# A graph layer on one core: a shorter last group, PSUM operands, and row fetches by ScalarE too

## The chip, the cores and the metric

One core of one Trainium2 chip runs the kernel. The metric is the device time of one execution in microseconds. Three runs before the change took 2103.76 to 2105.94 us, median 2105.41.

## The reference

6250 nodes carry 128 features (`x`, f32). 206250 edges (`src`, `dst`, sorted by `dst`) carry 128 attributes each. Two layers follow one another:

```python
msg  = relu(x[src] + edge_attr @ We.T + be)               # 206250 x 128
aggr = segment_sum(msg, dst, 6250)
h = (1 + eps) * x + aggr
h = relu(batchnorm(h @ W1.T + b1)) @ W2.T + b2
h = relu(layernorm(h) * ln_g + ln_b + x)
x = layernorm(x + h)                                      # end of layer 0
agg2 = segment_sum((x[src]) @ W, dst, 6250)
x = layernorm(x + agg2 + x @ W_self)                      # end of layer 1
```

## The kernel before

**Groups and steps.** The edges are cut into 202 groups (G) of 1024 (GE): 128 partitions by eight tiles (J = 8), in two halves (h = 0, 1) of four tiles (JH). The last group overlaps the one before it and a mask takes the doubled edges out. One loop, written out on every engine, works one group per step g.

**A step.** SP loads the edge attributes of the group after the next (L589). GpSimd gathers the rows `x[src]` of a tile, one indirect DMA per tile (L774), into one of four buffers `xg` (XB = 4); from group 6 on out of `x_plus_be`, which holds x + be. Before group g it waits for the products of group g-4 (L783). TensorE transposes the attributes of group g+1 (L1514), ScalarE copies them out of PSUM (L858), TensorE projects them with We (L1524). VectorE adds projection and gathered rows per half (L1245); for this it waits for the gather to land. ScalarE applies relu per half (L869). TensorE multiplies with a one-hot matrix of the edges' destinations, eight products of each half (`segments`, L1536); ScalarE copies the result (L864), TensorE folds it (L1545) and VectorE adds it to the accumulator `acc` (L1224).

**The second layer as counts.** The second sum over edges is done as a product with a matrix of edge counts. In steps 7 to 129 VectorE makes one-hot tables (`one_hots`, L1263 and L1265) from keys, TensorE multiplies them (`count`, L1581), and ScalarE casts each block out of PSUM (`evacuate`, L888) and stores 784 KB per two count groups (L891). A step has one or two count groups, 1.6 on average, four blocks each, spread over four places of the step. The keys come from 13 gathers of records (L807), which GpSimd does ahead of group 3 (WIN_AFTER = 3) once their indices are ready (L1123). From step 40 on blocks of the product with the counts (L1647) are strewn in, and the node network of 17 chunks is strewn in in 18 stages each (`stage`); stage 9 holds the layer norm's gain and shift (L1321, L1325).

**Row groups.** In every 14th group from 25 on GpSimd leaves out the last tile. SP fetches its 128 rows one by one: it loads eight row numbers into registers and issues one DMA of 512 bytes per row (L668), ten rows in a step, in 13 of the 14 steps ahead; VectorE adds them from `fetched` (L1242).

**Order.** Every engine's order is written out. ScalarE's in a step is: `double` (L877), halves of group g-1 (L864), casts, attributes of g+1 half 0, casts, node stages, half 1, casts (third part), relu of half 0, casts (fourth part), node stages, relu of half 1, node stages. TensorE's is: counts, blocks, transposes, counts, stages, blocks, transposes, counts, blocks, project half 0, fold, counts, stages, project half 1, stages, blocks, products of group g, the first half of which waits for relu 0 and the second for relu 1.

Of the kernel before, what the change touches and what calls it, by code (L numbers as in the profile page):

```python
# [13 lines left out]
P = 128  # L14
# [4 lines left out]
GE = P * J  # L19
W = 64  # L20
# [6 lines left out]
WIN_AFTER = 3  # L27
# [4 lines left out]
ROW_BATCH = 8  # L32

# [26 lines left out]
class Plan:  # L60
# [3 lines left out]
    def __init__(self, N, E):  # L64
# [15 lines left out]
        self.row_groups = list(range(ROW_FIRST, self.G - 1, ROW_TURN))  # L80
        self.counts_at()
# [20 lines left out]
    def gathered(self, g):  # L102

        return J - (g in self.row_groups)
# [4 lines left out]
    def row_steps(self):  # L109

        per = -(-P // (ROW_TURN - 1))
        rows, loads = {}, {}
        for k, g in enumerate(self.row_groups):
            at = g - 1 - ROW_TURN
# [119 lines left out]
def program(nc, x, src, dst, ea, eps, We, be, W1, b1, bn_g, bn_b, bn_rm, bn_rv, W2, b2, ln_g, ln_b,  # L234
# [5 lines left out]
    DUP = G * GE - E  # L240
    NPAD = 13 * WW
# [24 lines left out]
    with ctx:  # L266
# [54 lines left out]
        fold = sb("fold", [P, W])  # L321
        fetched = [sb(f"fetched{b}", [P, D]) for b in range(2)]
# [13 lines left out]
        keep1 = sb("keep1", [P, J])  # L336
        relm = sb("relm", [P, 2, J])
# [43 lines left out]

        s_const = sem("s_const")
        s_cw = sem("s_cw")
# [34 lines left out]
        s_row = [sem(f"s_row{b}") for b in range(2)]  # L418
        s_T = sem("s_T")
# [64 lines left out]
        def offset(g):  # L484
            return min(g * GE, E - GE)

# [28 lines left out]
        def arrived(k):  # L515
            return 16 * (k // 2 + 1) + 16 * (k == NCH - 1)
# [3 lines left out]
        PREP = 7 + 4 * 3  # L520
# [51 lines left out]
        def _(sp):  # L572
            def indices(k):
# [6 lines left out]
                if k == NCH - 1:  # L580
                    last = place(G - 1)
                    sp.dma_start(src_all[:, last, :], edges(src, E - GE)).then_inc(d_src[k % 2], 16)
                    sp.dma_start(dst_all[:, last, :], edges(dst, E - GE)).then_inc(d_dst[k % 2], 16)

            def attributes(g):
# [3 lines left out]
                sp.dma_start(ea_sb[b][:, :, :].rearrange("p j d -> p (j d)"), attrs(offset(g))).then_inc(s_ea[b], 16)  # L589
# [5 lines left out]
            sp.dma_start(bases[0:1, G - 1:G], dst[E - GE:E - GE + 1].rearrange("(o e) -> o e", o=1)).then_inc(e_bs, 16)  # L595
# [13 lines left out]
            sp.wait_ge(e_pl, 3)  # L609
# [61 lines left out]
            rows_at, row_loads = plan.row_steps()  # L671
# [6 lines left out]
            for g in range(STEPS):  # L678
# [14 lines left out]
                if g in row_loads:  # L693
                    row_indices(row_loads[g])
                if g in rows_at:
                    fetch_rows(*rows_at[g])
# [28 lines left out]
            sp.wait_ge(s_T, 2 * G)  # L725
# [36 lines left out]
        def _(pool):  # L762
# [7 lines left out]
                      allow_small_or_imprecise_dtypes=True).then_inc(s_ioc, 1)  # L770

            def gather(table, index, rows_, signal, tiles=J):
                for j in range(tiles):
# [13 lines left out]
            def constants():  # L787
                pool.iota(binid[:, :], [[P, BT]], base=0, channel_multiplier=1,
                          allow_small_or_imprecise_dtypes=True).then_inc(s_ioc, 1)
                pool.iota(iota_l[:, :], [[1, P]], base=0, channel_multiplier=0,  # L790
                          allow_small_or_imprecise_dtypes=True).then_inc(s_ioc, 1)
                pool.iota(iota_r[:, :], [[1, KEYS]], base=1, channel_multiplier=0,
                          allow_small_or_imprecise_dtypes=True).then_inc(s_ioc, 1)
# [3 lines left out]
                                   pattern=[[1, J]], channel_multiplier=J).then_inc(s_ioc, 1)  # L797

# [37 lines left out]
        def _(act):  # L836
# [98 lines left out]

            attributes(0, 0)
            attributes(0, 1)
            act.wait_ge(e_pl, 5)
            nc.scalar.copy(rec[:, :, 0, :], t1_i.rearrange("p (k e) -> p k e", k=RB)).then_inc(e_cp, 1)
            nc.scalar.copy(rec[:, :, 2, :], t2_i.rearrange("p (k e) -> p k e", k=RB)).then_inc(e_cp, 1)  # L940
            for g in range(STEPS):
# [20 lines left out]
                if g + 1 < G:  # L962
                    attributes(g + 1, 1)
                some(2)
                if g < G:
# [4 lines left out]
                if g < G:  # L970
# [3 lines left out]
                if g == 4:  # L974
# [4 lines left out]
                    nc.scalar.activation(bn_t[:, 1:2], bn_t[:, 0:1], ACT.Sqrt).then_inc(s_bn, 1)  # L979
                if g == CSTART - 2:  # L980
# [50 lines left out]
        def _(dve):  # L1031
# [40 lines left out]
            def one_hot(g):  # L1072
# [6 lines left out]
                where = rel[:, place(g), :]  # L1079
                if g == G - 1:  # L1080
                    where = masked(where, s_mask)
                nc.vector.tensor_tensor(hot[g % 2][:, :, :], where.unsqueeze(2).broadcast_to([P, J, W]),  # L1082
                                        tab_w.unsqueeze(1).broadcast_to([P, J, W]),
                                        ALU.is_equal).then_inc(s_hot, 1)

            def masked(where, signal):
                nc.vector.tensor_mul(relm[:, 0, :], where, keep[:, :]).then_inc(signal, 1)
                dve.wait_ge(signal, 1)
                nc.vector.tensor_add(relm[:, 1, :], relm[:, 0, :], keep1[:, :]).then_inc(signal, 1)
                dve.wait_ge(signal, 2)  # L1090
                return relm[:, 1, :]
# [6 lines left out]
            nc.vector.tensor_scalar(t2_i, dr_i, BD - 1, None, ALU.bitwise_and).then_inc(e_pl, 1)  # L1098
            dve.wait_ge(e_pl, 2)
            nc.vector.scalar_tensor_tensor(out=rec[:, :, 1, :], in0=t1_i.rearrange("p (k e) -> p k e", k=RB), scalar=1.0,  # L1100
                                           in1=t2_i.rearrange("p (k e) -> p k e", k=RB), op0=ALU.add,
                                           op1=ALU.add).then_inc(e_pl, 1)
# [708 lines left out]
```

## Time and profile before

| | before |
|---|---|
| median of three runs | 2105.41 us |
| profiled execution | 2111.32 us |
| its span | 2109.6 us |
| busy: TensorE, VectorE | 81%, 60% |
| busy: ScalarE, GpSimd | 45%, 73% |
| gathers by GpSimd, mean of one | 1555 + 48, 954 ns |

The span is from the first to the last instruction of one profiled execution. A share is busy time over the span. In the lists of waits the idle time in front of an instruction is put down to what ended it; "issue" is a pause that nothing in the profile explains. In the chain of waits each piece released the next.

### The profile page before, as it was taken

How to read it: one execution, taken by the hardware profiler on the slowest of the kernel's cores; microseconds unless marked ns; L12 is line 12 of the kernel's file. 1: busy time of each engine (PE TensorE's matmuls, PEld its weight loads, DVE VectorE, ACT ScalarE, POOL GpSimd, SP SyncE). 2: the span in 40 equal slices, each digit the busy share in tenths (PEclk: the TensorE clock that was granted, in tenths of full speed). 3: DMA queues.
4: the chain of work that ended last, by engine and by line, in shares of the span. 5: the costliest groups of instructions: out<-in, count | busy, mean ns of one | idle time of the engine just before them, and what ended most of it. 6: DMA issues, size and time to landing. Idle time of an engine off the chain costs nothing.

```text
span 2109.6 us, 44351 instructions
## 1 busy us (share of the span) xinstructions
PE 1705.4 (81%) x14357; PEld 1338.4 (63%) x14357; DVE 1261.1 (60%) x1982; ACT 959.1 (45%) x2107; POOL 1548.6 (73%) x1629
## 2 busy tenths in 40 slices
PE   5578787788877888879888888899879987878787
PEld 4466666666765666667666767666566655555554
DVE  6658776777686676786676777443233333333457
ACT  2256565555555555655555556433233222222323
POOL 6777777777777777777777777777777777777760
PEclk9789899999999999999999999999999999999988
DMA  7546556555655556666666756777657666666675
GB/s 224 179 132 201 181 188 198 166 184 181 208 188 176 180 179 215 199 202 205 207 195 201 236 192 202 224 204 220 197 150 205 185 188 187 160 174 170 174 172 140
DMA packets 386876, 399.16 MB, mean 189 GB/s; under 512 B 180158, under 2 KB 321082, under 8 KB 386002
## 3 DMA queue, kind: packets, MB, share of 16 engines
q1 hardware_dynamic: 318386, 209.33, 34.6%
q0 software_dynamic: 52128, 107.71, 19.1%
q10 hardware_dynamic: 16128, 79.21, 9.6%
q8 instruction: 120, 1.97, 0.4%
q14 instruction: 114, 0.93, 0.1%
HBM read 306.55 MB, written 89.55 MB: 188 GB/s over the span
## 4 chain that ended last, share of the span: by engine, by line
POOL 52%; issue 19%; PE 14%; DVE 11%; DMA 2%; DVEq 0%; ACT 0%; SPq 0%; ACTq 0%; POOLq 0%
POOL xg L774 52%; PE psD L1647 4%; DVE lr L1265 4%; PE psC L1581 3%; PE psM L1524 3%; DVE lr L1263 2%; PE psT L1514 2%; DMA xg<-x_plus_be,src_all 1%; DVE acc L1279 1%; PE psC L1647 1%; DVE hot L1082 1%; DVE parts_r L1116 1%; DMA ea<-in_edge_attr 1%; POOL lr L807 1%; PE psT L1536 1%
## 5 line engine op out<-in xcount | busy, mean ns | idle before, releaser
L774 POOL DMA_INDIRECT xg<-x_plus_be,src_all x1555 | 1483.9, 954 | 474.4 <-issue 471.0
L1524 PE MATMUL psM<-WeT,eaT 128*128 128x128 f32 x3232 | 482.8, 297 | 150.5 <-DVE xg L1245 146.5
L1524 PEld LDWEIGHTS psM<-WeT,eaT 128*128 128x128 f32 x3232 | 436.2, 208 | 184.9 <-issue 161.1
L888 ACT CAST cb_r<-psC 128x392 f16<-128x392 f32 x784 | 356.6, 494 | 245.0 <-PE psC L1581 240.7
L1581 PE MATMUL psC<-lr 128*128 128x196 f16 x3136 | 365.4, 255 | 122.8 <-DVE lr L1265 119.9
L1245 DVE TENSOR_TENSOR xg<-psM,xg 128x512 f32<-128x512 f32 x391 | 251.5, 683 | 337.8 <-DMA xg<-x_plus_be,src_all 337.3
L858 ACT COPY eaT<-psT 128x512 f32<-128x512 f32 x404 | 237.2, 587 | 334.2 <-PE psT L1514 325.9
L1581 PEld LDWEIGHTS psC<-lr 128*128 128x128 f16 x3136 | 274.7, 102 | 169.4 <-DVE lr L1265 157.1
L1265 DVE TENSOR_TENSOR lr<-psI,keyd 128x3136 f16<-128x3136 f16 x196 | 348.7, 1779 | 0.0
L869 ACT ACTIVATE xg<-xg 128x512 f32<-128x512 f32 x404 | 253.0, 635 | 152.2 <-DVE xg L1245 125.9
L1224 DVE TENSOR_TENSOR acc<-acc,psT 128x64 f32 x202 | 44.8, 222 | 442.0 <-PE psT L1545 432.2
L1514 PE MATMUL psT<-ident,ea 128*128 128x128 f32 x1616 | 257.9, 284 | 42.5 <-ACT eaT L858 17.5
L1647 PE MATMUL psD<-pn,parts_r 128*128 128x512 f16 (+1 forms) x1014 | 259.4, 379 | 29.6 <-DVE acc L1277 13.4
L1514 PEld LDWEIGHTS psT<-ident,ea 128*128 128x128 f32 x1616 | 198.6, 146 | 111.9 <-ACT eaT L858 37.9
L1536 PE MATMUL psT<-xg,hot 128*64 128x128 f32 x3232 | 237.4, 285 | 9.2 <-ACT xg L869 3.4
L1263 DVE TENSOR_TENSOR lr<-psI,keyd 128x2048 f16<-128x2048 f16 x196 | 238.1, 1215 | 0.0
L1536 PEld LDWEIGHTS psT<-xg,hot 128*64 128x64 f32 x3232 | 176.6, 139 | 69.2 <-issue 36.8
L1647 PE MATMUL psC<-pn,parts_r 128*128 128x512 f16 (+2 forms) x879 | 207.0, 367 | 12.1 <-DVE acc L1279 7.7
L864 ACT COPY half_sums<-psT 128x128 f32<-128x128 f32 x202 | 53.7, 266 | 301.2 <-PE psT L1536 289.2
L1647 PEld LDWEIGHTS psD<-pn,parts_r 128*128 128x128 bf16 x1014 | 94.5, 99 | 98.9 <-DVE acc L1277 14.9
L1082 DVE TENSOR_TENSOR hot<-dst_all,psI 128x512 f32<-128x512 f32 x201 | 136.6, 680 | 0.2 <-issue 0.2
L1647 PEld LDWEIGHTS psC<-pn,parts_r 128*128 128x128 bf16 (+1 forms) x879 | 80.2, 99 | 84.2 <-issue 12.4
(179 smaller groups left out, 847.4 us busy)
## 6 DMA issues: line engine op xcount, KB each, us to landing
ea<-in_edge_attr SPq DMA_DIRECT2D x202, 512.0 KB
counts<-cb_r ACTq DMA_DIRECT2D x98, 784.0 KB
pn<-counts SPq DMA_DIRECT2D x108, 512.0 KB
fetched<-x_plus_be SPq DMA_DIRECT2D x1664, 0.5 KB
xg<-x_plus_be,src_all POOLq DMA_INDIRECT x1555
pn<-counts SPq DMA_DIRECT2D x72, 256.0 KB
pn<-in_x SPq DMA_DIRECT2D x2, 1536.0 KB, 13.4
x_plus_be<-pn SPq DMA_DIRECT2D x2, 1536.0 KB
```

The lines of the kernel that those rows point to most:

```text
L774: pool.indirect_dma_start(rows_[:, j, :], None, table, bass.IndirectOffsetOnAxis(ap=index[:, j:j + 1], axis=0)).then_inc(signal, 16)
L858: nc.scalar.copy(eaT[h][:, :, :], psT[:, :].rearrange("p (j e) -> p j e", j=JH)).then_inc(s_eaT, 1)
L869: nc.scalar.activation(m, m, ACT.Relu).then_inc(s_msg, 1)
L888: nc.scalar.copy(to, psC[q % 2][:, 0:2 * KEYS].rearrange("p (b t d) -> p b t d", b=2, d=BD)).then_inc(c_ev, 1)
L1245: nc.vector.tensor_add(m, part_M, m).then_inc(s_pre, 1)
L1263: nc.vector.tensor_tensor(Lh[b].rearrange("p t (c u) -> p t c u", u=DUPW), table(tab_l, P), spread(0, P), ALU.is_equal)
L1265: nc.vector.tensor_tensor(Rh[b].rearrange("p t (c u) -> p t c u", u=DUPW), table(tab_r, KEYS), spread(1, KEYS), ALU.is_equal).then_inc(c_h ...
L1514: ins = nc.tensor.transpose(psT[:, j * P:(j + 1) * P], ea_sb[b][:, h * JH + j, :], ident[:, :])
L1524: ins = nc.tensor.matmul(psM[h][:, j * D:(j + 1) * D], eaT[h][:, j, :], WeT[:, :], start=True, stop=True)
L1536: ins = nc.tensor.matmul(psT[q:q + W, 0:D], hot[g % 2][:, j, :], xg[g % XB][:, j, :], start=j < 2, stop=j >= J - 2, skip_group_check=True)
L1581: ins = nc.tensor.matmul(psC[q % 2][:, i * KEYS:(i + 1) * KEYS], Lh[b][:, m, :], Rh[b][:, m, :], start=t == 0, stop=t == TW - 1)
L1647: ins = nc.tensor.matmul(bank_of[r][:, 0:m * PD].rearrange("p (g f) -> p g f", f=PD), a, pc[:, :, k, :], start=st_, stop=sp_)
```

## The change

1. Eight groups (32, 54, ... 186; ACT_FIRST 32, ACT_TURN 22) leave their last tile to ScalarE. It fetches the 128 rows as SP does, seven in a step over 19 steps, with its own registers and its own two buffers. Its fetches stand between the third part of the casts and relu of half 0. SP loads their row numbers.
2. The last group has 512 edges (LE), four tiles, one half. All waits on halves count HALVES = 2G - 1.
3. WIN_AFTER = 4: the window gathers come after group 3.
4. On VectorE the destination's low bits (L1098) go to PSUM in four pieces and are read from there (L1100 in four pieces). The layer norm's gain and shift are copied to PSUM once, in step 8, and read from there (L1321, L1325).
5. The 13 copies `slow` of L1142 are made by ScalarE in four copies at the end of step 4; TensorE and VectorE wait for them by `w_slow`.
6. Three iotas of GpSimd move ahead of group 0's gathers, and a second mask is made behind them.

```diff
-WIN_AFTER = 3
+WIN_AFTER = 4
+ACT_TURN = 22
+ACT_FIRST = 32
...
     def gathered(self, g):
-        return J - (g in self.row_groups)
+        return JH if g == self.G - 1 else J - (g in self.row_groups) - (g in self.act_groups)
...
+        lows = [(psC[0][:, 0:512].bitcast(I32), 0, 512), (psC[1][:, 0:512].bitcast(I32), 512, 1024),
+                (psN[:, 0:512].bitcast(I32), 1024, 1536), (psI[:, 226:354].bitcast(I32), 1536, ROWE)]
...
@@ ScalarE
+            def fetch_rows(k, a, b):
+                if a == 0:
+                    act.wait_ge(a_ix[k % 2], ring(k, 2))
+                    if k >= 2:
+                        act.wait_ge(s_pre, 2 * plan.act_groups[k - 2] + H)
+                for p in range(a, b):
+                    if p % ROW_BATCH == 0:
+                        i = p // ROW_BATCH
+                        _, row_now["at"] = nc.values_load_multi_w_load_instructions(
+                            act_ix[k % 2][i:i + 1, :], engines=[mybir.EngineType.Activation], ...
+                    act.dma_start(act_fetched[k % 2][p:p + 1, :],
+                                  xb_dram[bass.ds(row_now["at"][p % ROW_BATCH], 1), :]).then_inc(a_row[k % 2], 16)
...
                 some(2)
+                if g in rows_at:
+                    fetch_rows(*rows_at[g])
                 if g < G:
                     relu(g, 0)
...
+                if g == 4:
+                    act.wait_ge(w_g, 16 * BT)
+                    for i in range(0, BT, 4):
+                        m = min(BT, i + 4) - i
+                        nc.scalar.copy(slow[:, i:i + m, :].rearrange("p i (k e) -> p i k e", k=WB), ...
@@ VectorE
-            nc.vector.tensor_scalar(t2_i, dr_i, BD - 1, None, ALU.bitwise_and).then_inc(e_pl, 1)
+            for low, a, b in lows:
+                nc.vector.tensor_scalar(low, dr_i[:, a:b], BD - 1, None, ALU.bitwise_and).then_inc(e_pl, 1)
...
-                for i in range(BT):
-                    nc.vector.tensor_copy(slow[:, i, :].rearrange("p (k e) -> p k e", k=WB),
-                                          wr[:, i, :, 0, :]).then_inc(w_key, 1)
...
-                                              rows[0:r, 1, :].unsqueeze(1).broadcast_to([r, n_, D])))
+                                              ln_gain[0:r, :].unsqueeze(1).broadcast_to([r, n_, D])))
```

## Rows read from the trace of the kernel before

**Rows 1.** the page: span, busy time, chain that ended last, a group

```profile
span 2109.6 us, 44351 instructions
...
PE 1705.4 (81%) x14357; PEld 1338.4 (63%) x14357; DVE 1261.1 (60%) x1982; ACT 959.1 (45%) x2107; POOL 1548.6 (73%) x1629
...
POOL 52%; issue 19%; PE 14%; DVE 11%; DMA 2%; DVEq 0%; ACT 0%; SPq 0%; ACTq 0%; POOLq 0%
...
L774 POOL DMA_INDIRECT xg<-x_plus_be,src_all x1555 | 1483.9, 954 | 474.4 <-issue 471.0
```

**Rows 2.** waits of GpSimd: engine, line, releaser, us in total, times, longest

```profile
POOL xg L774 <- issue: 485.2, 1591, 0.3
```

**Rows 3.** timeline of GpSimd: start, us, engine, line, operation, idle before

```profile
19.52 2.68 POOL L774 DMA_INDIRECT xg<-in_x,src_all  x1 [0.30 <-issue]
...
24.36 0.96 POOL L774 DMA_INDIRECT xg<-in_x,src_all  x1 [0.30 <-issue]
...
43.53 0.94 POOL L807 DMA_INDIRECT lr<-edge_records,idx  x1 [5.69 <-DVE idx L1123]
...
90.27 3.83 POOL L774 DMA_INDIRECT xg<-x_plus_be,src_all  x1 [0.30 <-issue]
...
254.88 1.45 POOL L774 DMA_INDIRECT xg<-x_plus_be,src_all  x1 [0.30 <-issue]
```

**Rows 4.** timeline of VectorE beside those gathers

```profile
19.13 1.89 DVE L1100 SCALAR_TENSOR_TENSOR cb_r<-parts_r 128x1664 f16<-128x1664 int32 x1
...
23.29 1.78 DVE L1116 TENSOR_SCALAR parts_r<-win,fb 128x1664 f16<-128x1664 f16 x3
...
91.44 1.84 DVE L1142 COPY parts_r<-lr 128x256 f16<-128x256 f16 x13
```

**Rows 5.** timeline of SP's queue: ten row fetches

```profile
1575.30 4.89 SPq L668 DMA_DIRECT2D fetched<-x_plus_be  x10
```

**Rows 6.** windows of L1536 and of L774 from 0 to 1258, then timeline lines

```profile
0.00:1258.00 1258.00, 143.58 (x1920) 104.09 (x1920) 0.95 0.62 193
...
0.00:1258.00 1258.00, 934.48 (x975) 0.95 0.62 193
...
1264.48 0.66 PE L1536 MATMUL psT<-xg,hot 128*64 128x128 f32 x8 [0.58 <-ACT xg L869]
...
1270.41 0.95 POOL L774 DMA_INDIRECT xg<-x_plus_be,src_all  x1 [0.30 <-issue]
```

**Rows 7.** waits of ScalarE, TensorE and VectorE, 120 to 1320 us

```profile
ACT cb_r L888 <- PE psC L1581: 235.1, 238, 2.9
...
ACT xg L869 <- DVE xg L1245: 35.2, 21, 3.5
...
PE psC L1581 <- DVE lr L1265: 116.9, 129, 2.3
...
DVE xg L1245 <- DMA xg<-x_plus_be,src_all: 69.8, 32, 5.0
```

**Rows 8.** timeline of one step with eight count blocks

```profile
1010.83 0.65 ACT L869 ACTIVATE xg<-xg 128x512 f32<-128x512 f32 x1
...
1011.70 0.88 ACT L888 CAST cb_r<-psC 128x392 f16<-128x392 f32 x2 [0.22 <-PE psC L1581]
...
1013.66 0.66 PE L1536 MATMUL psT<-xg,hot 128*64 128x128 f32 x8 [0.15 <-ACT xg L869]
...
1015.16 0.28 PEld L1581 LDWEIGHTS psC<-lr 128*128 128x128 f16 x4 [1.09 <-DVE lr L1265]
```

**Rows 9.** timeline of TensorE, then windows: PE, PEld, DVE, ACT, POOL, PEclk, DMA, GB/s

```profile
1258.78 1.95 PE L1524 MATMUL psM<-WeT,eaT 128*128 128x128 f32 x8 [4.20 <-DVE xg L1245]
...
1258.90:1262.30 3.40, 3.40 (x19) 3.31 (x20) 1.45 (x4) 0.88 (x2) 2.54 (x3) 0.50 0.20 55
...
1156.50:1258.50 102.00, 87.19 (x791) 70.60 (x789) 73.21 (x95) 57.47 (x126) 77.30 (x82) 1.00 0.67 213
```

**Rows 10.** chain of waits from 2000 us, in order of time

```profile
2007.17 5.07 DMA xg<-x_plus_be,src_all
```

More of the change, by code:

```diff
@@ L19 @@
 GE = P * J
+LE = P * JH
 W = 64
@@ L80, in __init__ @@
         self.row_groups = list(range(ROW_FIRST, self.G - 1, ROW_TURN))
+        self.act_groups = list(range(ACT_FIRST, self.G - 1, ACT_TURN))
+        assert not set(self.row_groups) & set(self.act_groups)
         self.counts_at()
@@ L321, in program @@
         fold = sb("fold", [P, W])
+        act_fetched = [sb(f"act_fetched{b}", [P, D]) for b in range(2)]
+        act_ix = [sb(f"act_ix{b}", [P // ROW_BATCH, ROW_BATCH], I32) for b in range(2)]
         fetched = [sb(f"fetched{b}", [P, D]) for b in range(2)]
@@ L418, in program @@
         s_row = [sem(f"s_row{b}") for b in range(2)]
+        a_ix = [sem(f"a_ix{b}") for b in range(2)]
+        a_row = [sem(f"a_row{b}") for b in range(2)]
         s_T = sem("s_T")
@@ L482, in attrs, with tiles, parts_of @@
             return ea[bass.ds(off, GE), :].rearrange("(p j) d -> p (j d)", j=J)
-        def offset(g):
-            return min(g * GE, E - GE)
+        def tiles(g):
+            return JH if g == G - 1 else J
+        def parts_of(g):
+            return tiles(g) // JH
         def later(value):
@@ L934, in windows @@
                                ).then_inc(w_ev, 1)
+            row_now = {}
+            def fetch_rows(k, a, b):
+                if a == 0:
+                    act.wait_ge(a_ix[k % 2], ring(k, 2))
+                    if k >= 2:
+                        act.wait_ge(s_pre, 2 * plan.act_groups[k - 2] + H)
[3 more added lines that the diff above has]
+                        _, row_now["at"] = nc.values_load_multi_w_load_instructions(
+                            act_ix[k % 2][i:i + 1, :], engines=[mybir.EngineType.Activation], min_val=0, max_val=N - 1,
+                            skip_runtime_bounds_check_because="src holds node numbers, as the gathers of GpSimd take them")
+                    act.dma_start(act_fetched[k % 2][p:p + 1, :],
+                                  xb_dram[bass.ds(row_now["at"][p % ROW_BATCH], 1), :]).then_inc(a_row[k % 2], 16)
+            rows_at, _ = plan.row_steps(plan.act_groups, ACT_TURN)
             attributes(0, 0)
             attributes(0, 1)
-            act.wait_ge(e_pl, 5)
+            act.wait_ge(e_pl, KEYED + 2)
             nc.scalar.copy(rec[:, :, 0, :], t1_i.rearrange("p (k e) -> p k e", k=RB)).then_inc(e_cp, 1)
@@ L969, in _ @@
                     stage(0, c, k)
-                if g < G:
+                if g < G and parts_of(g) > 1:
                     relu(g, 1)
@@ L1530, in segments @@
                     pe.wait_ge(s_acc, g)
-                pe.wait_ge(s_eaT, min(2 * g + 4, 2 * G))
-                for j in range(J):
+                pe.wait_ge(s_eaT, min(2 * g + 4, HALVES))
+                n = tiles(g)
+                for j in range(n):
                     if j % JH == 0:
@@ L1684, in _ @@
                 denses(1)
-                if g + 1 < G:
+                if g + 1 < G and parts_of(g + 1) > 1:
                     transposes(g + 1, 1)
@@ L1695, in _ @@
                     stage(0, c, k)
-                if g + 1 < G:
+                if g + 1 < G and parts_of(g + 1) > 1:
                     project(g + 1, 1)
```

151 lines of the change are left out of this document (98 added, 53 removed).

## The prediction

> **What bounds the kernel now.** I read the page first: the chain that ended last runs 52% on GpSimd's gathers and 19% on the pause in front of each of them, while TensorE is busy 81%, VectorE 60% and ScalarE 45% [rows 1]. GpSimd's own waits say the same: 1591 pauses of at most 0.3 us in front of L774 [rows 2]. A gather and its pause cost 0.954 + 474.4/1555 = 1.26 us, so eight tiles of a group set a step of 10.0 us [rows 1]. The timeline of GpSimd shows the even beat (0.96) and what breaks it: a gather of 2.68, the wait of 5.69 for the window indices, a gather of 3.83 [rows 3].
>
> The second bound is the consumer, the chain of TensorE, VectorE and ScalarE that works one group per step. GpSimd may start group g only when the one-hot products of group g-4 are done (four buffers). At 1258 us the products of groups 0 to 119 were done (1920 matmuls) and 975 gathers begun, 982 tiles with the seven left to SP by then: GpSimd was at the sixth tile of group 122. Two gathers of it and seven of group 123 (its eighth tile is SP's) follow, and the tenth from there, at 1270.4, opens group 124. The products of group 120, for which it must wait, ended at 1265.1: 5.3 us of margin [rows 6]. Elsewhere in the steps with counting the consumer has slack only where VectorE waits for a gather to land: 69.8 us in all between 120 and 1320 us [rows 7]. So until step 129 the consumer can bear 69.8 + 5.3 = 75 us of new delay; what is beyond, GpSimd waits out.
>
> **The gains, part by part.** The profiled execution took 2111.3 us, 5.9 above the median of 2105.4; I sum against the former and take 5.9 off.
> - Eight gathers go to ScalarE (groups 32, 54, ... 186): 8 x 1.26 = 10.1.
> - Group 3 is gathered ahead of the windows. The indices are ready at 43.2, eight gathers take 10.1, so the 5.69 wait becomes a pause of 0.30: 5.4 [rows 3]. Next in line is GpSimd's own beat. The windows themselves come 10.1 - 5.4 = 4.7 later; the keys that wait for them stand behind group 4's sums, whose eight gathers (10.1) cover that.
> - The key record's second operand comes from PSUM. The gather of 2.68 lies beside L1100, which reads two SBUF operands [rows 3, 4]; the excess is 1.7. Bounds 0 and 1.7, I take 1.5: the f16 comparisons of L1116 that follow have a gather of 0.96 beside them.
> - The 13 copies of L1142 (1.84 us) leave VectorE; they lie under the gather of 3.83, excess 2.9 [rows 3, 4]. Bounds 0 and 2.9; I take 1.8. ScalarE gets four copies in step 4, 3328 elements; at the 0.88 us of two casts of 392 [rows 8] that is 3.7 us. What hides them is that GpSimd, up to four groups ahead, waits for no products there [rows 2]; with that gone they cost 3.7.
> - LN gain and shift from PSUM: L1321 and L1325 are two of the three operations of stage 9 that fall on the gather of 1.45 [rows 3], excess 0.5, 0.2 to 0.3 of it theirs; some 14 stages of that size: 3, bounds 0 and 7.
> - The last group has four tiles. The chain leaves GpSimd at 2007.2 [rows 10], so its four dropped gathers (5.0) are off the path; what counts is half a step of consumer work: 2, bounds 0 and 5.
> - Three constants ahead of the first gather, one mask more behind group 0: tenths, taken as nothing.
>
> Sum 23.8. The Trainium skill (SBUF — State Buffer, Who interferes with whom) says that VectorE holds the port pair it shares with GpSimd in its 2-port modes as well as, for reads, with two SBUF inputs. By that the int32 scalars that stay in SBUF would go on stretching gathers and the copies' removal would bring all of 2.9; the sum would be 23 to 25. That L1116 leaves the gather beside it at 0.96 does not agree.
>
> **The cost: seven row fetches in ScalarE's step.** They stand behind the third part of the casts (L888) and ahead of relu(g,0). SP needs 4.89 us for ten rows, register load included [rows 5], 0.48 each; ScalarE should need the same, 3.4 us for seven. Behind them in ScalarE's queue: relu(g,0), the last casts, relu(g,1); for the relus wait the one-hot products, for these everything else of the next step on TensorE.
>
> One step with eight count blocks shows how little room there is [rows 8]. relu 0 starts at 1010.83 without a wait, right behind the casts; the second half of the products starts at 1013.66, having waited for relu 1. The next counting then waits 1.09 us for VectorE's one-hots. With 3.4 us put in front of 1010.83, 0.4 of it under the running cast, relu 0 is 3.0 later and the products about 2.8 (0.2 is a wait of the casts). The 1.09 absorbs a part: 1.7 us net.
>
> Over all steps with counting: fetches run in 19 of every 22 steps, so in 106 of steps 9 to 129. Gross 106 x 3.4, less 12 for the five short last steps: 348. Off go 0.4 x 106 = 42 under the running cast; 35 that relus wait for VectorE; a quarter of the casts' 235.1 of waits (those behind relu 0), 59; and 116.9 x 106/121 = 102 that TensorE waits for one-hots [rows 7]. Left: 110 us. Bounds: nothing, if ScalarE's idle 55% hides all; 306, if no wait absorbs any.
>
> The clock: behind a pause of 4.20 us, TensorE ran 3.4 us at a granted 0.50, the lower level of 1.2 GHz, while from 1156.5 to 1258.5, with pauses of 1 to 2 us, it had 1.00 [rows 9]. The new pauses are of about 3 us (the 2.8 above). A fall costs up to 1.7 us. Bounds 0 and 106 x 1.7 = 180; I take 10, nearer to the row without falls.
>
> So the consumer is delayed 120, of which 75 is absorbed: GpSimd ends step 129 45 us later than before. What it gained until then is swallowed, since it waits for the consumer. Behind step 129 ScalarE has spare time and the fetches hide; there the gains are three gathers (3.8), the later node stages (1.3) and the last group (2): 7. Net +38, less 5.9 from 2149.3: **2143 us, I say 2142**.
>
> The Trainium skill (DMA: Bandwidth & Descriptors, Issuing engines are not separate DMA queues) says that issuing from several engines saves only the sequencer's time, usually small beside the transfer. By its "small" the fetches would cost nothing: the first rival. The rows of SP have 0.48 us per row of 512 bytes, which is not small for a step of 10.
>
> **Rivals.**
> 1. ScalarE hides the fetches; faster. The mechanism: in each step it waits for TensorE anyway (casts 235.1 us [rows 7]), and the fetch slides into these waits. It decides where the net delay stays under 75 us in 106 steps, 0.7 per step, down to nothing. Time: 2111.3 - 23.8 - 5.9 = 2082. For it: ScalarE is busy only 45%, and I may count too few waits. Against: the step of rows 8, where nothing in front of relu 0 is free.
> 2. Between: net delay about 80, no fall of the clock. 80 - 75 - 7 = -2: 2103, within 2095 to 2115.
> 3. Cascade: the pauses pull the clock down in every second fetch step (53 x 1.7 = 90), and half of the one-hot waits don't absorb (51). 110 + 90 + 51 - 75 - 7 = +169: 2274. For it: pauses of 3 us recur every step. Against: 3 us are shorter than the pause in rows 9.
> 4. It does not do what it says: the rows land late, since ScalarE's queue also holds the 784 KB stores. The last row is issued five steps ahead of use; under 3 in 100, no case of its own.
>
> **Chances.** Forecast 0.48 (own range 2120 to 2185), rival 1 0.27, rival 2 0.13, rival 3 0.12 (2185 up). Range 2080 to 2215: it takes in rival 1's value, rival 2 and the lower part of 3. About 0.2% (4 us) is what a measurement can tell from no change. Faster by more: 0.27 and 0.05 of rival 2, 0.32; within: 0.06; slower: 0.62.
>
> **What would show it.** Right: GpSimd's waits list hundredfold waits for L1536, 40 to 60 us in all, in the stretch from 900 to 1350 us; ScalarE's fetches 3.4 us a step; TensorE's waits for relu (L869) grow from a few us to 200 or more, and those for the one-hots (L1265) shrink; VectorE's waits for landings vanish before 1300 and stay behind it. The first windows gather starts without a wait; the gather beside the keys is 2 us, not 3.83. Wrong: GpSimd never waits (rival 1), or TensorE's granted clock up to 1258 us falls from 0.95 [rows 6] to 0.85 or less (rival 3), or the row fetches take another time on ScalarE than on SP.

## The result, and the profile after

| | before | after |
|---|---|---|
| median of the runs | 2105.43 us (2103.76 to 2105.94, 4 runs) | 2233.59 us (2228.24 to 2236.39, 4 runs) |
| ratio, 95% interval | | 1.0607 (1.0592 to 1.0623) |
| span of the profiled run | 2109.6 us | 2229.9 us |
| granted clock of TensorE, mean | 0.947 | 0.919 |

The change makes the kernel 128 us slower. The forecast was 2142 us with a range up to 2215. The side holds, and so does the path (late relus, late products, GpSimd waiting); the size does not, and the clock took a part that I had given to rival 3. I read the views of after in the order of the prediction.

The page of after: span, busy time, the chain that ended last, and the group of GpSimd's gathers.

```profile
span 2229.9 us, 47523 instructions
...
PE 1765.0 (79%) x14337; PEld 1371.7 (62%) x14337; DVE 1255.9 (56%) x1985; ACT 960.9 (43%) x2109; POOL 1529.2 (69%) x1619
...
PE 31%; ACTq 16%; DVE 13%; ACT 13%; issue 12%; POOL 12%; DMA 1%; DVEq 0%; SPq 0%; POOLq 0%
POOL xg L822 12%; ACTq L995 11%; PE psC L1663 6%; PE psD L1729 6%; PE psT L1592 6%; ACT cb_r L934 5%; PE psT L1615 5%; ACT xg L915 5%; DVE lr L1339 4%; ACTq L992 4%; PE psM L1602 4%; PE psC L1729 3%; ACT eaT L904 3%; DVE lr L1337 2%; ACTq L
...
L822 POOL DMA_INDIRECT xg<-x_plus_be,src_all x1543 | 1466.4, 950 | 616.2 <-issue 443.4
```

In [rows 1] the chain ran 52% on GpSimd and 19% on its pauses. Here GpSimd has 12%, and ScalarE's queue, which was at 0%, has 16%: 11% on L995, the row fetch, and 4% on L992, the load of row numbers into registers. Of the busy times only TensorE's moved much, 1705 to 1765 us, at a lower granted clock. The other engines work no more than before; they wait for each other.

The waits of GpSimd in the whole run (engine, line, releaser: us in total, times, longest), one line of before and two of after.

```profile
POOL xg L774 <- PE psT L1536: 3.4, 11, 0.3
...
POOL xg L822 <- issue: 457.0, 1499, 0.3
POOL xg L822 <- PE psT L1615: 173.0, 90, 6.7
```

The waits of the consumer between 120 and 1320 us, the stretch of [rows 7]: first TensorE's for the relus in before, then those of after.

```profile
PE psT L1536 <- ACT xg L869: 3.2, 18, 0.6
...
ACT xg L915 <- issue: 267.4, 86, 5.0
...
ACT cb_r L934 <- PE psC L1663: 67.3, 132, 1.8
...
PE psT L1615 <- ACT xg L915: 222.7, 170, 4.5
PE psC L1663 <- DVE lr L1339: 20.1, 28, 1.6
```

GpSimd waited for products 3.4 us before and waits 173.0 now. ScalarE's relus have a line of their own, 267.4 us behind "issue": that is the queue fetching rows. TensorE waits 222.7 us for relus, where it waited 3.2. Against [rows 7], its waits for the one-hots fell from 116.9 to 20.1 and ScalarE's for counts from 235.1 to 67.3: the slack that was there is used up. VectorE's 69.8 us of waits for landings have no line left in this stretch.

One step in the timeline of after shows the mechanism (start, us, engine, line, operation, idle before).

```profile
1265.48 0.94 POOL L822 DMA_INDIRECT xg<-x_plus_be,src_all  x1 [4.43 <-PE psT L1615]
...
1266.46 0.60 PE L1592 MATMUL psT<-ident,ea 128*128 128x128 f32 x4
...
1269.68 0.23 ACTq L995 DMA_DIRECT2D act_fetched<-x_plus_be  x1
...
1270.07 3.56 ACTq L995 DMA_DIRECT2D act_fetched<-x_plus_be  x6
...
1273.68 0.63 ACT L915 ACTIVATE xg<-xg 128x512 f32<-128x512 f32 x1 [3.46 <-issue]
...
1274.46 0.66 PE L1615 MATMUL psT<-xg,hot 128*64 128x128 f32 x8 [2.26 <-ACT xg L915]
...
1276.19 0.70 PE L1615 MATMUL psT<-xg,hot 128*64 128x128 f32 x8 [1.08 <-ACT xg L915]
...
1277.17 0.94 POOL L822 DMA_INDIRECT xg<-x_plus_be,src_all  x1 [2.01 <-PE psT L1615]
...
1278.74 1.06 PE L1592 MATMUL psT<-ident,ea 128*128 128x128 f32 x4
```

From 1269.68 to 1273.63 ScalarE's queue issues seven rows, and relu 0 waits behind them. The products start after a wait of 2.26 us, their second half after another of 1.08, and GpSimd, four groups ahead, waits 2.01 us for their end. The last line is the second cost: four transposes take 1.06 us. A step earlier, at 1266.46, the same four took 0.60. The windows say why (the first is of before, the others of after; length in us; busy time and count of PE, PEld, DVE, ACT, POOL; granted clock, DMA share, GB/s).

```profile
120.00:1320.00 1200.00, 973.59 (x8801) 809.21 (x8801) 881.62 (x1119) 676.44 (x1471) 908.98 (x955) 0.96 0.62 194
...
120.00:1320.00 1200.00, 929.73 (x7896) 762.83 (x7897) 788.36 (x1002) 609.51 (x1324) 817.03 (x862) 0.90 0.56 174
...
1277.00:1279.80 2.80, 2.80 (x13) 1.94 (x12) 0.00 (x0) 0.69 (x2) 2.02 (x3) 0.50 0.50 191
1273.70:1277.00 3.30, 1.46 (x18) 1.02 (x19) 1.88 (x3) 2.06 (x5) 1.16 (x2) 0.95 0.43 148
```

Behind the two waits for the relus, 2.26 and 1.08 us with 0.66 us of products between them, TensorE runs from 1277.0 to 1279.8 at a granted 0.50, its lower level of 1.2 GHz. [rows 9] showed that behind one pause of 4.20 us. Added up over the clock records of steps 9 to 129, it ran at the lower level for 92 us in 24 stretches before, and for 253 us in 58 stretches after. Over 120 to 1320 us the granted clock is 0.90, against 0.96 before.

Of the gains on GpSimd, two show at once. The timeline of GpSimd in after, at the first gather of windows and beside the keys:

```profile
46.21 0.95 POOL L853 DMA_INDIRECT lr<-edge_records,idx  x1 [0.31 <-issue]
...
82.41 0.94 POOL L822 DMA_INDIRECT xg<-x_plus_be,src_all  x1 [0.30 <-issue]
83.66 1.24 POOL L822 DMA_INDIRECT xg<-x_plus_be,src_all  x1 [0.30 <-issue]
85.20 2.47 POOL L822 DMA_INDIRECT xg<-x_plus_be,src_all  x1 [0.30 <-issue]
```

The wait of 5.69 in [rows 3] is a pause of 0.31, and the gather of 3.83 is one of 2.47.

**Where the time goes, step by step.** I use one measure below: the end of the products of a group, against the same group of before, by the start times of their matmuls (L1615 in after). It comes from one profiled execution of each kernel, and that of before took 5.9 us more than the median, so differences of a few us say nothing. In after it is -5.8 us at group 9, +17 at 31, +57.5 at 75, +133.9 at 129, and +119.1 at 200. The loss is made in the steps with counting, about 1.2 us per step; behind them 15 us come back.

### The profile page after: what moved, and what is told of

It reads as the page before. It is cut to its first block, busy times and chain, and to the rows that moved or that the text cites. A ratio compares the mean times of both kernels' runs of the same rounds, so it can differ in the third digit from the quotient of the medians.

```text
span 2229.9 us, 47523 instructions
## 1 busy us (share of the span) xinstructions
PE 1765.0 (79%) x14337; PEld 1371.7 (62%) x14337; DVE 1255.9 (56%) x1985; ACT 960.9 (43%) x2109; POOL 1529.2 (69%) x1619
## 4 chain that ended last, share of the span: by engine, by line
PE 31%; ACTq 16%; DVE 13%; ACT 13%; issue 12%; POOL 12%; DMA 1%; DVEq 0%; SPq 0%; POOLq 0%
POOL xg L822 12%; ACTq L995 11%; PE psC L1663 6%; PE psD L1729 6%; PE psT L1592 6%; ACT cb_r L934 5%; PE psT L1615 5%; ACT xg L915 5%; DVE lr L1339 4%; ACTq L992 4%; PE psM L1602 4%; PE psC L1729 3%; ACT eaT L904 3%; DVE lr L1337 2%; ACTq L937 1%
## 5 line engine op out<-in xcount | busy, mean ns | idle before, releaser
L822 POOL DMA_INDIRECT xg<-x_plus_be,src_all x1543 | 1466.4, 950 | 616.2 <-issue 443.4
L1602 PE MATMUL psM<-WeT,eaT 128*128 128x128 f32 x3224 | 461.4, 289 | 64.6 <-DVE xg L1319 61.9
L1615 PE MATMUL psT<-xg,hot 128*64 128x128 f32 x3224 | 272.8, 303 | 277.2 <-ACT xg L915 274.6
L1602 PEld LDWEIGHTS psM<-WeT,eaT 128*128 128x128 f32 x3224 | 419.1, 201 | 90.0 <-issue 69.6
L1615 PEld LDWEIGHTS psT<-xg,hot 128*64 128x64 f32 x3224 | 190.7, 147 | 360.8 <-issue 248.4
L1663 PE MATMUL psC<-lr 128*128 128x196 f16 x3136 | 389.2, 266 | 24.1 <-DVE lr L1339 23.7
L1319 DVE TENSOR_TENSOR xg<-psM,xg 128x512 f32<-128x512 f32 x382 | 245.5, 681 | 179.2 <-DMA xg<-x_plus_be,src_all 178.2
L1663 PEld LDWEIGHTS psC<-lr 128*128 128x128 f16 x3136 | 290.8, 107 | 70.2 <-DVE lr L1339 33.0
L1592 PE MATMUL psT<-ident,ea 128*128 128x128 f32 x1612 | 277.3, 300 | 38.1 <-ACT half_sums L910 13.2
L1592 PEld LDWEIGHTS psT<-ident,ea 128*128 128x128 f32 x1612 | 214.0, 155 | 113.5 <-ACT eaT L904 33.2
L1729 PE MATMUL psD<-pn,parts_r 128*128 128x512 f16 (+1 forms) x1014 | 273.7, 395 | 12.0 <-DVE acc L1353 5.7
```

Of the source, the lines that this page charges most:

```text
L822: pool.indirect_dma_start(rows_[:, j, :], None, table, bass.IndirectOffsetOnAxis(ap=index[:, j:j + 1], axis=0)).then_inc(signal, 16)
L1319: nc.vector.tensor_add(m, part_M, m).then_inc(s_pre, 1)
L1592: ins = nc.tensor.transpose(psT[:, j * P:(j + 1) * P], ea_sb[b][:, h * JH + j, :], ident[:, :])
L1602: ins = nc.tensor.matmul(psM[h][:, j * D:(j + 1) * D], eaT[h][:, j, :], WeT[:, :], start=True, stop=True)
L1615: ins = nc.tensor.matmul(psT[q:q + W, 0:D], hot[g % 2][:, j, :], xg[g % XB][:, j, :], start=j < 2, stop=j >= n - 2, skip_group_check=True)
L1663: ins = nc.tensor.matmul(psC[q % 2][:, i * KEYS:(i + 1) * KEYS], Lh[b][:, m, :], Rh[b][:, m, :], start=t == 0, stop=t == TW - 1)
```

## The experiments

Each kernel ran beside the kernel before on the same chip, and ratios are to it. "Fetch time" is the time from the first to the last instruction of each unbroken block of L995 and L992 in ScalarE's queue, summed over steps 9 to 129. "Products of 129" is the measure above.

| kernel | rows a step, places | fetch time, us | products of 129, us | time, us | ratio |
|---|---|---|---|---|---|
| no fetches on ScalarE | none | 0 | -11 | 2099.9 | 0.9954 |
| three rows | 3, one | 217 | +4 | 2103.1 | 0.9984 |
| fixed addresses | 7, one | 243 | -2 | 2096.9 | 0.9954 |
| five rows | 5, one | 305 | +28 | 2120.2 | 1.0055 |
| the change | 7, one | 412 | +134 | 2233.6 | 1.0607 |
| behind relu 1 | 7, one | 437 | +126 | 2217.9 | 1.0528 |
| two places | 7, two | 452 | +34 | 2131.9 | 1.0115 |
| five places | 7, five | 406 | -10 | 2092.4 | 0.9918 |
| ten rows, five places | 10, five | 607 | +44 | 2133.9 | 1.0123 |

**The change without ScalarE's fetches.** This measures the other parts together.

```diff
-        self.act_groups = list(range(ACT_FIRST, self.G - 1, ACT_TURN))
+        self.act_groups = []
```

> The changed kernel without ScalarE's fetches (no act groups), all else kept. Theory A, ScalarE's fetches are the whole loss and the other parts bring what the sum says: 23.8 less the 10.1 of the eight gathers, 13.7, so about 2092 us. Rival B, another part of the change costs too (the casts of step 4, one-half waits, PSUM operands): over 2105.

Measured: 2099.94 us against 2109.68, ratio 0.9954 (0.9937 to 0.9970). The other edits bring 9.7 us, with the interval 6 to 13; the prediction's sum for them was 23.8 - 10.1 = 13.7. The trace agrees that nothing else is lost: GpSimd waits 1.2 us for products, and the clock's lower level has 109 us in 21 stretches.

**The kernel before with ScalarE's fetches alone.**

```diff
+        self.act_groups = list(range(ACT_FIRST, self.G - 1, ACT_TURN))
...
+                if g in rows_at:
+                    fetch_rows(*rows_at[g])
                 if g < G:
                     relu(g, 0)
```

> The kernel before with ScalarE's fetches alone. Theory A: in the counting GpSimd waits for the consumer, so that the other parts' gains are swallowed there; only the last group and what lies behind step 129 is missing, so 2234 + 5, about 2239 us. Rival: gains and loss add, 2234 + 13.7, about 2248.

Measured: 2243.18 us, ratio 1.0629 (1.0594 to 1.0664), products of 129 at +140. The loss is the fetches' alone. Whether the gains of the other edits are swallowed, on which the two expectations differed, is left open by the times: 0.0022 between the ratios (4.6 us) lies within the interval.

**Idle matmuls ahead of the products.** The change, with 12 idle matmuls ahead of the first half of each group's products and 8 ahead of the second, in steps 9 to 129, so that TensorE doesn't pause while it waits for the relus. They disturb the sums, so only the time is read.

```diff
                     if j % JH == 0:
+                        if 9 <= g < 130:
+                            for _ in range(12 if j == 0 else 8):
+                                nc.tensor.matmul(psT[:, 256:384], zero16[:, :], ident16[:, 0:128], start=True, stop=True,
+                                                 skip_group_check=True)
                         pe.wait_ge(s_msg, 2 * g + j // JH + 1)
```

> The changed kernel with idle matmuls (zero weights, 12 ahead of the first half of the products and 8 ahead of the second, in steps 9 to 129), which fill TensorE's pauses. Theory C, the granted clock is the mis-sized term (low stretches in the counting grew from 92 to 253 us, up to 80 us of them lost): 2165 to 2205 us, and granted clock up from 0.91 to 0.96. Rival A, the queue of ScalarE alone: 2230 to 2245 whatever the clock.

Measured: 2198.21 us, ratio 1.0416 (1.0394 to 1.0437) where the change has 1.0607: 0.0191 x 2109.7 = 40 us come back. GpSimd's waits for products in the whole run are

```profile
POOL xg L822 <- PE psT L1619: 132.7, 74, 6.8
```

where the change has 173.0, and the window of 120 to 1320 us is

```profile
120.00:1320.00 1200.00, 1033.41 (x10371) 866.39 (x10370) 815.77 (x1036) 625.24 (x1368) 842.94 (x888) 0.97 0.58 181
```

The granted clock of this stretch is 0.97 instead of 0.90, with 96 us at the lower level in 25 stretches, as in the kernel before, and the products of 129 come at +97.5 instead of +133.9. So 36 us of the delay there are the clock's, and 97.5 stay with the clock up.

**The same idle matmuls without the fetches**, as a control; the edit is against the kernel with idle matmuls.

```diff
-        self.act_groups = list(range(ACT_FIRST, self.G - 1, ACT_TURN))
+        self.act_groups = []
```

> The control of the run with idle matmuls: the same 12 and 8 idle matmuls ahead of the halves of the products in steps 9 to 129, with no fetches on ScalarE. The idle matmuls disturb the sums; only the time is read. If they cost nothing where the clock is up anyway, the ratio is that of the kernel without fetches, 0.995, within 0.003, and then the 40 us that they gave back beside the fetches are all the clock's. If they cost TensorE time themselves (20 x 0.05 to 0.1 us a step) the ratio is 1.00 to 1.03, and the clock's share is larger than 40 us by that.

Measured: 2101.22 us, ratio 0.9976 (0.9965 to 0.9987), 4.6 us above the kernel without both (0.0022 x 2106); the products of 129 at -1.4 against -11.3. The idle matmuls cost up to 10 us themselves, so the clock's share of the delay is 36 us, or up to 46.

**Fixed addresses.** The change without the loads of row numbers: the rows of the eight tiles are not the edges' own, and only the time is read.

```diff
-                    if p % ROW_BATCH == 0:
-                        i = p // ROW_BATCH
-                        _, row_now["at"] = nc.values_load_multi_w_load_instructions(
...
                     act.dma_start(act_fetched[k % 2][p:p + 1, :],
-                                  xb_dram[bass.ds(row_now["at"][p % ROW_BATCH], 1), :]).then_inc(a_row[k % 2], 16)
+                                  xb_dram[p:p + 1, :]).then_inc(a_row[k % 2], 16)
```

> The changed kernel with the block at its place but without the register loads: each row is fetched from a fixed address, so seven rows cost 2.9 us instead of 3.6. The eight rows groups hold are not the edges' ones; only the time is read. If the register loads matter as they measure (0.7 us a step on average and 0.9 where one falls), 106 x 0.7 = 74 us of the block goes, and with it part of the falls of the clock: ratio 1.02 to 1.035. Rival: a load hides or the clock falls as often as before, ratio above 1.045.

Measured: 2096.90 us, ratio 0.9954 (0.9939 to 0.9969). Nearly nothing is lost, which neither number had: the ratio is that of the kernel without fetches, so the 10.1 us that eight gathers less are worth are missing, and GpSimd still waits 14.5 us for products. ScalarE's timeline in this kernel and then in the change shows that more than the load went.

```profile
1261.20 1.54 ACTq L990 DMA_DIRECT2D act_fetched<-x_plus_be  x5
1262.79 0.63 ACT L915 ACTIVATE xg<-xg 128x512 f32<-128x512 f32 x1 [1.32 <-issue]
```

```profile
1105.57 2.86 ACTq L995 DMA_DIRECT2D act_fetched<-x_plus_be  x7
1108.48 0.63 ACT L915 ACTIVATE xg<-xg 128x512 f32<-128x512 f32 x1 [3.22 <-issue]
...
1115.49 5.81 ACTq L995 DMA_DIRECT2D act_fetched<-x_plus_be  x7
1121.35 0.63 ACT L915 ACTIVATE xg<-xg 128x512 f32<-128x512 f32 x1 [5.51 <-DVE xg L1319]
```

A row with a fixed address takes 1.54/5 = 0.31 us. A row with its address in a register takes 2.86/7 = 0.41. The second block of the change has a register load in it and takes 5.81. (VectorE's sums of that step, L1319, run until 1121.12, so not all of the relu's 5.51 is the block's.) The fetch time fell from 412 to 243 us, by 1.6 us per step and not by the 0.7 that I expected, and nearly the whole loss went with it.

**Three rows a step**, in half as many groups.

```diff
-ACT_TURN = 22
-ACT_FIRST = 32
+ACT_TURN = 44
+ACT_FIRST = 54
```

> The changed kernel with a tile in every 44th group instead of every 22nd: four groups, three rows a step instead of seven, at the same place ahead of relu 0. A block is then 1.3 to 1.6 us. By theory A (delay beyond the slack of some 0.7 us a step is lost, and pauses under 2 us leave the clock alone) it costs about nothing: ratio 0.995 to 1.003, about 3 us from the kernel without ScalarE's fetches (0.9954). If the loss goes with the number of rows (3/7 of 133 us), the ratio is 1.02 to 1.025.

Measured: 2103.08 us, ratio 0.9984 (0.9973 to 0.9996), inside the range of the theory of a slack. The loss doesn't go with the number of rows: 3/7 of it would be a ratio of 1.02. But the fetches aren't free even here: the ratio is 0.0030 (6 us) above that of the kernel without fetches, and GpSimd waits 18.2 us for products.

**Five rows a step**, between the two.

```diff
-ACT_TURN = 22
-ACT_FIRST = 32
+ACT_TURN = 28
+ACT_FIRST = 46
```

> The changed kernel with a tile in every 28th group from 46 on: six groups and five rows a step, one block ahead of relu 0 of about 5 x 0.57 = 2.9 us, between the 2.3 us of fixed addresses (no loss) and the 3.9 of the change (133 us lost). If delay beyond some 2.4 us a step is lost one for one (a plain queue), some 100 steps x 0.45 = 45 us: ratio 1.013 to 1.022. If the loss comes by the clock, which falls only behind pauses over 3 us, the falls stay as few as before and the ratio is 0.995 to 1.003.

Measured: 2120.15 us, ratio 1.0055 (1.0037 to 1.0073), under the first range and above the second. The products of 129 come 28.5 + 11.3 = 40 us behind those of the kernel without fetches, close to the 45 of a plain queue; 14 of them are back at group 200 (14.9). The lower level of the clock has 126 us in 32 stretches, so it takes a small part already. That it falls only behind pauses over 3 us, as I had it there, isn't so: the step above and a row of before below show shorter ones. From here to the change, fetch time grows by 107 us and the delay by 105: between these two kernels each microsecond of ScalarE's queue counts in full, the clock's share within.

**The block behind relu 1**, ahead of a place where ScalarE waits for the products anyway.

```diff
-                if g in rows_at:
-                    fetch_rows(*rows_at[g])
                 if g < G:
                     relu(g, 0)
...
                 if g < G and parts_of(g) > 1:
                     relu(g, 1)
+                if g in rows_at:
+                    fetch_rows(*rows_at[g])
```

> The changed kernel with the same block of seven fetches a step moved by one place: from ahead of relu 0 to behind relu 1, where ScalarE then waits for the products (half_sums: 281 us of waits in the kernel with the fetches spread out). Theory A, place and length of the block decide: a block of 3.6 us in front of a wait of some 2.3 us a step is delayed 1.3 us net, much less than the 2 us net a step measured in front of relu 0; the loss shrinks to a ratio of 1.00 to 1.03 against the kernel before, GpSimd's waits for the products from 173 us to under 80, and the clock in counting is at 0.93 or more. Theory B, only the total of ScalarE's time counts: ratio 1.05 to 1.06 as in the changed kernel, but then the spread version should have been slow too. Theory C, any block of 3 us starves somebody: a new wait takes the place, half_sums and with them the casts come late, ratio 1.04 or more.

Measured: 2217.92 us, ratio 1.0528 (1.0506 to 1.0550). My theory that the place decides falls; the third one holds. The second, that only the total counts, has this ratio too, and falls with the next run. The waits of this kernel from 120 to 1320 us show the new victim:

```profile
ACT half_sums L910 <- issue: 174.6, 49, 5.2
...
ACT keyd L923 <- issue: 64.4, 18, 4.2
...
PE psT L1592 <- ACT half_sums L910: 110.1, 68, 3.2
PE psC L1663 <- DVE lr L1339: 106.3, 114, 1.9
...
PE psT L1615 <- ACT xg L915: 5.1, 26, 0.7
```

TensorE no longer waits for relus (5.1 us), and waits 110.1 us for the copy of the sums instead, at the transposes of the next group.

**Seven rows at five places**: two ahead of the copy of the sums, two behind it, one ahead of each copy of the attributes, one ahead of relu 0.

```diff
+                cuts = [min(b_, a_ + c) for c in (0, 2, 4, 5, 6, 7)]
...
+                fetch(0)
                 if 1 <= g <= G:
                     halves(g - 1)
+                fetch(1)
                 some(0)
+                fetch(2)
                 if g + 1 < G:
                     attributes(g + 1, 0)
...
```

> The changed kernel with the seven rows of a step spread over five places of ScalarE's step: two ahead of the copy behind the products, two behind it, one ahead of each attribute copy, one ahead of relu 0. Theory A, what costs is that all seven stand in one block ahead of relu 0, while ScalarE waits elsewhere: 2110 to 2150. Rival, ScalarE's order is tight everywhere: 2210 to 2240.

Measured: 2092.44 us, ratio 0.9918 (0.9902 to 0.9935). This beats the kernel before by 17 us and the kernel without fetches, on the same chip, by 7.5 us, of the 10.1 that eight gathers less are worth. Fetch time is 406 us, as in the change, and the delay is gone. So it is not the total that counts, nor are the fetches dear in themselves: what costs is where they stand. GpSimd waits 2.7 us for products in the whole run:

```profile
POOL xg L822 <- issue: 481.9, 1580, 0.3
...
POOL xg L822 <- PE psT L1625: 2.7, 9, 0.3
```

ScalarE's timeline of one step:

```profile
1261.39 1.36 ACTq L995 DMA_DIRECT2D act_fetched<-x_plus_be  x2
1263.00 0.27 ACT L910 COPY half_sums<-psT 128x128 f32<-128x128 f32 x1 [1.07 <-PE psT L1625]
1263.13 1.78 ACTq L995 DMA_DIRECT2D act_fetched<-x_plus_be  x2
...
1267.64 0.23 ACTq L995 DMA_DIRECT2D act_fetched<-x_plus_be  x1
1268.03 0.64 ACT L915 ACTIVATE xg<-xg 128x512 f32<-128x512 f32 x1
```

The first two rows end before the products do: the copy of the sums still waits 1.07 us for TensorE. The one row ahead of relu 0 lies under the operation before it, and the relu starts without a wait.

**Seven rows at two places**, four ahead of relu 0 and three behind relu 1.

```diff
+                m_ = min(b_, a_ + 4)
                 if g in rows_at:
-                    fetch_rows(*rows_at[g])
+                    fetch_rows(k_, a_, m_)
...
                     relu(g, 1)
+                if g in rows_at and b_ > m_:
+                    fetch_rows(k_, m_, b_)
```

> The changed kernel with the seven rows of a step in two blocks: four ahead of relu 0 and three behind relu 1, some 2.2 and 1.7 us, 3.9 in a step as before. Theory A2, the length of one unbroken block decides (fixed addresses with 2.3 us a block: ratio 0.9954; 3.9 us at either of two places: 1.053 to 1.061): both blocks are under 2.3 us, so the loss goes nearly all, ratio 0.993 to 1.005. Theory D, the sum of ScalarE's extra time per step decides beyond some 2.4 us, and the spread version escapes only since it lies under waits at five places: ratio 1.03 to 1.06.

Measured: 2131.86 us, ratio 1.0115 (1.0098 to 1.0132), between the theories. Most of the loss went, 134 - 34 = 100 us of it, so the length of a block matters; but two blocks of 2.1 and 2.3 us on average are not free, as one of 2.3 nearly is, so the sum matters too. A reading that fits all of these kernels is that each wait in ScalarE's step absorbs what is put right ahead of it, up to its own length. No run tests it place by place.

**Ten rows at five places**, in every 14th group; the edit is against the kernel with seven rows at five places.

```diff
-ACT_TURN = 22
+ACT_TURN = 14
...
-                cuts = [min(b_, a_ + c) for c in (0, 2, 4, 5, 6, 7)]
+                cuts = [min(b_, a_ + c) for c in (0, 3, 6, 7, 8, 10)]
```

> The version with the fetches at five places, with ten rows a step instead of seven (a tile in every 14th group from 32 on, 13 groups instead of 8; places 3, 3, 1, 1, 2 rows). Each further group saves GpSimd 1.26 us, 5 x 1.26 = 6. If ScalarE still bears it: ratio 0.988 to 0.991 (the seven rows gave 0.9918). If 10 rows (5.7 us a step) are beyond what it bears, the products come late again: ratio over 0.996, and GpSimd waits for them 20 us or more.

Measured: 2133.86 us, ratio 1.0123 (1.0106 to 1.0140): too many. GpSimd waits for products 70.2 us. At five places ScalarE bears the 406 us of seven rows and not the 607 of ten.

**Only the groups behind the counting.**

```diff
-        self.act_groups = list(range(ACT_FIRST, self.G - 1, ACT_TURN))
+        self.act_groups = [152, 174, 196]
```

> The changed kernel with ScalarE's tiles in groups 152, 174 and 196 only: the blocks of seven run from step 129 to 194, behind the counting. If they hide there, as the prediction took, the three tiles give 3 x 1.26 = 3.8 us against the kernel without ScalarE's fetches (0.9954): ratio 0.992 to 0.995, and no waits of GpSimd for the products over a few us. If blocks cost there too: ratio 1.00 or more.

Measured: 2095.89 us, ratio 0.9949 (0.9932 to 0.9965), 0.0005 under the kernel without fetches: the 3.8 us of three gathers can't be told from nothing in the times, but a ratio of 1.00, which blocks that cost there would give, is excluded. GpSimd waits 5.3 us for products. From group 129 to 200 this kernel gains 9.6 us on the kernel before and the one without fetches 4.4, which agrees with fetches that hide there.

## Why the prediction was wrong

The forecast had the path right: the fetches ahead of relu 0 make the products late, and GpSimd waits for them. It said +45 us at group 129; measured +134. The time lies in the stretch that I gave to rival 3 (2185 up), with 12 chances in 100. Rival 3 had 90 us for the clock and 51 for one-hot waits that don't absorb; the runs show 36 to 46 and about 5, so its price was wrong as well. Two terms of the forecast's sum were too small.

1. **The price of a fetch step, 3.4 us: 3.9 measured.** Gross I had 348 us; the fetch time is 412, so 64 us more. The term went by one row, ten fetches of SP in 4.89 us [rows 5], and took it for the whole block with its register loads. It holds only the second of two loads. The row begins with the first DMA, at 1575.30, and the other load (L665) stands just ahead of it:

```profile
L665 SPq TENSOR_LOAD <-row_ix x1: 688/688/688, 1574.4 to 1574.4; - x1
```

From there the ten rows took 5.8 us. The row was also one of the short ones in its view. The trace of before has 34 such rows between 1000 and 1400 us, 5.65 us on average, and among them

```profile
1010.13 5.55 SPq L668 DMA_DIRECT2D fetched<-x_plus_be  x10
...
1039.11 7.95 SPq L668 DMA_DIRECT2D fetched<-x_plus_be  x10
```

Counted from a leading load on, all 156 blocks of ten in that trace take 5.79 us on average. At 0.58 us per row, seven cost 4.05 us; ScalarE showed 3.9. The evidence was in the trace of before. What stretches a block is the register load: in steps 9 to 129 of the change the 90 blocks of seven with a load in them take 4.17 us on average, the 11 without one 2.98. All 128 loads of the change have this row (shortest, median and longest in ns), with a mean of 970:

```profile
L992 ACTq TENSOR_LOAD <-act_ix x128: 722/837/3393, 137.2 to 1964.0; - x128
```

The Trainium skill (DMA: Bandwidth & Descriptors, Latency and other measured facts) gives `tensor_load` a floor of about 600 ns; the row agrees, with 722 as the shortest.

2. **The clock, 10 us: 36 to 46 measured.** I took the value near the row without falls, since 3 us are shorter than the 4.20 of [rows 9]. The trace of before has falls behind shorter waits than that, as a row of TensorE and the window behind it show:

```profile
251.93 1.48 PE L1581 MATMUL psC<-lr 128*128 128x196 f16 x8 [1.65 <-DVE lr L1265]
...
252.00:255.40 3.40, 3.40 (x21) 3.14 (x22) 3.37 (x4) 2.01 (x4) 2.48 (x4) 0.50 0.25 65
```

So the two stretches of [rows 9] did not tell what a wait does. The trace of after has 34 stretches more than before in 106 fetch steps: about one in three, where rival 3 had one in two and 90 us. The bounds 0 to 180 held the value, my choice inside them did not.

Together: 45 + 64 + 26 to 36 is 135 to 145, and 134 was measured. With the clock left out it is 45 - 10 + 64 = 99; with the clock held up it was 97.5, or 88 if the idle matmuls' own 10 are taken off.

**The absorbed part was right in sum.** The prediction let 348 + 10 - 45 = 313 us of ScalarE's queue vanish in waits and in the 75 us of margin. With the clock held up, 411 us of fetch time made 97.5 us of delay: 313 absorbed (or some us more, as the control has it). Its parts can be compared only where a wait has one cause: the one-hot waits shrank by 97 us (102 predicted), VectorE's waits for landings by all of 69.8, ScalarE's waits for counts by 168, where I had 59. Behind this last figure are steps that ran late as a whole.

**The other steps.**
- Behind step 129: I had GpSimd's delay stay at 45 there, less 7 of gains. 15 us came back, of which the kernel without fetches has 4 on its own.
- GpSimd's waits for products: 40 to 60 us predicted, 173.0 measured. It's the same miss, seen from the other end. TensorE's waits for relus "200 or more": 222.7, right.
- The granted clock up to 1258 us, 0.95 in [rows 6], where 0.85 or less was to mean rival 3: 0.90, between the two.
- The gains without the eight gathers: 13.7, against 9.7 (6 to 13) measured. The window wait went in full, 5.69 to 0.31. The gather stretched beside the key record: 2.68 in [rows 3], with neighbours of 1.80 and 1.55; the four longest in the change's timeline from 15 to 27 us are 1.49, 1.18, 1.55 and 1.18. In excess over 0.94 that is 3.2 before and 1.6 after, 1.6 gained where I took 1.5.
- The copies of L1142: 1.8 taken, bounds 0 and 2.9. The excess of the gathers beside the keys is 3.3 before and 1.8 after, 1.5 gained; in the kernel without fetches, whose gathers fall otherwise against the keys, the two are 1.21 and 1.28, and 2.7 gained. By the port rule that the prediction took from the Trainium skill (SBUF — State Buffer, Who interferes with whom) all of 2.9 would come; the run without fetches is near to that, the change's is not. What stretched its gather of 2.47 isn't shown: L1211, the key comparisons on VectorE, runs beside it, but from 81.62 on also beside the gather of 0.94 at 82.41.
- Rival 1, that ScalarE hides the fetches, is what happens when they lie at five places. It failed in the change for the reason given against it: nothing ahead of relu 0 is free. That it fails behind relu 1 as well I would not have said.
- The parts for the gain and shift in PSUM (3) and for the short last group (2) have no run of their own. What the gathers behind 100 us take over 0.943 us each adds up to 14.6 us in before, 8.9 in the kernel without fetches and 12.3 in the one with five places, so something of the first is there. On the second the runs say nothing.
- The range ended at 2215, inside the case that I gave 12 in 100. Both missed terms pull the same way, and 64 us of the price alone carry the sum from 2142 to 2206. The bound that was missing is the one on the price: I gave 3.4 us no range at all.

**What stays open.** How long a pause brings the clock down isn't settled by these runs, and no kernel held the clock up at no cost: the clock's share is 36 to 46 us, not one number. Whether the slow register loads come from DMA traffic or from other queues was not tried, nor which of the five places bears how much.

## What to carry to other kernels

A DMA in ScalarE's queue held up what stood behind it, though no busy share shows it: ScalarE was at 45% and had no 3.9 us to give in one piece at either place tried, yet nearly the same time at five places cost at most some 3 us in all and made the best kernel here (0.9918). Before moving DMAs to an idle-looking engine, list its waits in order, put into each no more than its length, and take the mean of all blocks of the queue, loads included, as the price, not one row. Then look at what the new pauses do to TensorE's clock: here it added 36 to 46 us to a delay of 88 to 98.

## What the hardware showed that I had not expected

- A DMA of one row of 512 bytes takes ScalarE's queue 0.31 us with a fixed address and 0.41 with the address in a register; the load of eight addresses takes 0.84 us at the median and up to 3.4 us.
- The granted clock fell to 0.50 behind waits of 2.26 and 1.08 us with products between them, and in the kernel before behind one of 1.65 us, while another stretch with waits of 1 to 2 us had 1.00 [rows 9]. With a wait for the relus in most steps there are 58 stretches at 0.50 in 121 steps, against 24 before. With idle matmuls in these waits there were 25.
